# A new order of the half step on all engines, in smaller pieces, with the loops written out

### What is the reference?

```python
def ffn(x):                                   # weights: int32 / 127, hidden size 768
    return (silu(x @ wg.T) * (x @ wu.T)) @ wd.T

def ssm(x):                                   # inner size 512, state size 128
    x_in, z = split(x @ in_proj_w.T)
    xc = causal_conv(x_in, conv_w, taps=4) + conv_b
    dt_r, Bm, _ = split(xc @ x_proj_w.T, [16, 144])
    delta = clip(softplus(dt_r @ dt_proj_w.T + dt_proj_b), 0.001, 0.1)
    A_bar = exp(delta * A);  B_bar = (A_bar - 1) / A * Bm
    hs = scan(h = A_bar * h + B_bar)           # along the tokens
    return ((hs @ C_proj_w.T + xc * D) * silu(z)) @ out_proj_w.T

x = x + 0.5 * ffn(layernorm(x));  x = x + ssm(layernorm(x));  x = x + 0.5 * ffn(layernorm(x))
```

### What was edited?

TensorE's order is now a list of single products (`iz0`, `gate3`, `up3`), single blocks of tokens (`down01`) and half turns (`turn0`, two of four transposed blocks), and the products of the two halves of the input projection (`ix` and `iz`) are interleaved with each other and with those of C. Half step 0 follows the same list. The other engines follow in an order of the same fineness: VectorE issues single taps of the convolution, single normalised blocks and single statistics between other work. The first tap of the convolution with its bias moves from VectorE, which read the scaled copy in SBUF, to ScalarE, which reads the PSUM bank of the product (`conv_begin`), so ScalarE reads that bank twice. The hardware loops of all engines are gone and the half steps 1 to 8 are written out. In the excerpt, the removed lines of ScalarE's and VectorE's old `half` are not shown, since they stand in the kernel before; GpSimd's order changes likewise.

```diff
-LOOPS = STEPS - 1
...
+ORDER = (("iz0", "B"), ("ix0", "B"), ("ix1", "B"), ("iz1", "B"), ("ix2", "B"), ("turn0", "C"), ("turn1", "C"),
+         ("ix3", "B"), ("iz2", "B"), ("gate0", "C"), ("up0", "C"), ("gate1", "C"), ("up1", "C"),
+         ("gate2", "C"), ("iz3", "B"), ("up2", "C"), ("gate3", "C"), ("up3", "C"), ("gate4", "C"),
+         ("up4", "C"), ("gate5", "C"), ("up5", "C"), ("xp0", "B"), ("turn0", "A"), ("xp1", "B"),
+         ("down00", "C"), ("down01", "C"), ("turn1", "A"), ("down10", "C"), ("down11", "C"), ("gate0", "A"),
+         ("up0", "A"), ("gate1", "A"), ("up1", "A"), ("gate2", "A"), ("up2", "A"), ("gate3", "A"),
+         ("up3", "A"), ("gate4", "A"), ("up4", "A"), ("gate5", "A"), ("cp0", "B"), ("up5", "A"), ("cp1", "B"),
+         ("cp2", "B"), ("cp3", "B"), ("down00", "A"), ("down01", "A"), ("down10", "A"), ("down11", "A"),
+         ("out00", "B"), ("out01", "B"), ("out10", "B"), ("turn0", "Bnext"), ("turn1", "Bnext"),
+         ("out11", "B"))
+
+
 def tensor_order(h):
...
-    if h == 0:
-        steps = [("ix", "B"), ("iz", "B"), ("gu1", "A"), ("xp", "B"), ("gu2", "A"), ("cp", "B"), ("down", "A")]
-    else:
-        steps = [("ix", "B"), ("turn", "C"), ("iz", "B"), ("gu0", "C"), ("gu1", "C"), ("gu2", "C"),
-                 ("xp", "B"), ("turn", "A"), ("down", "C"), ("gu0", "A"), ("gu1", "A"), ("gu2", "A"),
-                 ("cp", "B"), ("down", "A")]
-    steps += [("out0", "B"), ("out1", "B"), ("turn", "Bnext"), ("out2", "B")]
-    return [(what, part, h) for what, part in steps if has("A" if part == "Bnext" else part, h)]
...
+    done = tensor_order(-1) if h == 0 else ()
+    return [(what, part, h) for what, part in ORDER
+            if has("A" if part == "Bnext" else part, h) and (what, part, h) not in done]
...
+            def conv_begin(g, chunks):
+
+                wait(act, yu_half, IC * g.index(-1))
+                for m in chunks:
+                    bank, uses = g.bank(f"ix{m}")
+                    act.wait_ge(q_full[bank], uses)
+                    act.activation(XC[g.b][:, m, :], q[bank][:, :], ACT.Identity, bias=CB[:, m:m + 1],
+                                   scale=RW3[:, m:m + 1]).then_inc(xc_begun, 1)
...
             def half(g):
+                B, C, A = g.has("B"), g.has("C"), g.has("A")
+                ahead, prior = Half(g.h + 1), Half(g.h - 1)
+                if B:
+                    conv_begin(g, (0,))
+                    conv_in(g, (0,))
+                    silu_z(g, (0,))
+                    conv_begin(g, (1,))
+                    conv_in(g, (1,))
+                    conv_begin(g, (2,))
                     conv_high(g, (0,))
+                if C:
+                    norm_hi(g, "C", (0, 1))
+                if B:
+                    silu_z(g, (1,))
+                    conv_in(g, (2,))
+                    conv_begin(g, (3,))
+                    conv_in(g, (3,))
+                    silu_z(g, (2,))
+                if C:
+                    gate(g, "C", (0,))
+                    hidden_high(g, "C", (0,))
+                    gate(g, "C", (1, 2))
+                    hidden_high(g, "C", (1,))
+                if B:
+                    silu_z(g, (3,))
+                    conv_high(g, (1,))
+                if C:
+                    gate(g, "C", (3,))
+                    hidden_high(g, "C", (2,))
+                    gate(g, "C", (4,))
+                if B:
+                    conv_high(g, (2, 3))
+                if C:
+                    hidden_high(g, "C", (3,))
+                    gate(g, "C", (5,))
+                    hidden_high(g, "C", (4,))
+                if B:
+                    act.preload_act_table_set("natural_log_exp_and_others")
+                    softplus_exp(g)
+                if C:
+                    hidden_high(g, "C", (5,))
+                if B:
+                    softplus_log(g)
+                    decay_relu(g)
+                    decay_exp(g)
+                    table(ACT.Silu, 4)
+                if A and g.h > 0:
+                    norm_hi(g, "A", (0, 1))
+                    gate(g, "A", (0,))
+                if B:
+                    input_in(g)
+                if A and g.h > 0:
+                    gate(g, "A", (1,))
+                    hidden_high(g, "A", (0,))
+                if A:
+                    gate(g, "A", (2,))
+                if A and g.h > 0:
+                    hidden_high(g, "A", (1,))
+                if A:
+                    gate(g, "A", (3,))
+                    hidden_high(g, "A", (2,))
+                    gate(g, "A", (4,))
+                    hidden_high(g, "A", (3,))
+                    gate(g, "A", (5,))
+                    hidden_high(g, "A", (4, 5))
+                    norm_hi(g, "Bnext", (0, 1))
 
...
-                    if k == TAPS - 1:
+                    if k == TAPS - 2:
+                        dve.wait_ge(xc_begun, IC * g.index() + m + 1)
                         dve.wait_ge(xi_ready, IC * g.index() + m + 1)
-                        dve.tensor_scalar(XC[s][:, m, :], XI[s][:, m, k:k + TILE], CW[:, m, k:k + 1],
-                                          CB[:, m:m + 1], ALU.mult, ALU.add).then_inc(conv_step, 1)
                     else:
-                        dve.wait_ge(conv_step, TAPS * (IC * g.index() + m) + TAPS - 1 - k)
-                        dve.scalar_tensor_tensor(out=XC[s][:, m, :], in0=XI[s][:, m, k:k + TILE],
-                                                 scalar=CW[:, m, k:k + 1], in1=XC[s][:, m, :],
-                                                 op0=ALU.mult, op1=ALU.add).then_inc(conv_step, 1)
-                if m == IC - 1 and taps[-1] == 0:
-
-                    dve.wait_ge(conv_step, TAPS * IC * g.index(1))
-                    dve.tensor_copy(XI[s][:, :, 0:TAPS - 1], XI[s][:, :, TILE:TILE + TAPS - 1])\
-                        .then_inc(xi_free, 1)
...
+                dve.tensor_tensor(RW3[:, :], CW[:, :, TAPS - 1], RIV[:, 0:IC], ALU.mult).then_inc(const_ready, 1)
...
                 B, C, A = g.has("B"), g.has("C"), g.has("A")
+                ahead, prior = Half(g.h + 1), Half(g.h - 1)
+                if prior.has("B"):
+                    residual(prior, "B", 1)
+                if C:
+                    stats(g, "C", (2, 3))
                     variance(g, "C")
+                if A and g.h > 0:
+                    stats(g, "A", (1, 2))
+                if C:
+                    normalize(g, "C", (0,))
+                if B:
+                    conv(g, 0, (2,))
+                if C:
+                    normalize(g, "C", (1,))
+                if B:
+                    conv(g, 0, (1,))
+                if C:
+                    normalize(g, "C", (2, 3))
+                if B:
+                    conv(g, 0, (0,))
+                    conv(g, 1, (2,))
+                if prior.has("B"):
+                    carry(prior)
+                if A and g.h > 0:
+                    stats(g, "A", (3,))
+                if C:
+                    norm_lo(g, "C", (0, 1))
+                if B:
+                    conv(g, 1, (1,))
+                if A and g.h > 0:
+                    variance(g, "A")
+                if B:
+                    conv(g, 1, (0,))
+                    conv(g, 2, (2,))
                 if C:
                     hidden(g, "C", (0,))
                 if B:
+                    conv(g, 2, (1,))
                 if C:
                     hidden(g, "C", (1,))
                 if B:
+                    conv(g, 2, (0,))
+                    conv(g, 3, (2,))
+                if C:
+                    hidden(g, "C", (2, 3))
                 if B:
                     conv(g, 3, (1, 0))
                 if A and g.h > 0:
+                    normalize(g, "A", (0,))
                 if C:
                     hidden(g, "C", (4,))
                 if A and g.h > 0:
+                    normalize(g, "A", (1,))
+                if B:
+                    delta_in(g)
                 if C:
                     hidden(g, "C", (5,))
                 if A and g.h > 0:
+                    normalize(g, "A", (2,))
+                if B:
                     if g.h == 0:
+                        decay_rate()
+                        decay_series()
                         decay_finish()
                     delta(g)
                 if A and g.h > 0:
+                    normalize(g, "A", (3,))
+                    norm_lo(g, "A", (0, 1))
+                if B:
+                    series(g, (0, 1, 2, 3))
+                    decay_out(g)
                 if A and g.h > 0:
                     hidden(g, "A", (0,))
                 if B:
+                    input_out(g)
+                if A and g.h > 0:
+                    hidden(g, "A", (1,))
+                if A:
+                    hidden(g, "A", (2, 3))
+                if B:
                     scan(g)
+                if A:
+                    hidden(g, "A", (4,))
+                if C:
                     residual(g, "C", 0)
```

(145 more changed lines are left out.)

341 lines of the change are left out of this document (120 added, 221 removed).

### What did one profiled run look like?

How to read it: one execution, slowest core, us unless ns; L and a number is a source line. 1 busy time by engine, 2 the same in 40 slices (tenths; PEclk the granted TensorE clock), 3 DMA queues, 4 the chain that set the end, 5 groups by cost and what they waited for, 6 DMA issues and landing times.

```text
span 568.8 us, 8689 instructions
## 1 busy us (share of the span) xinstructions
PE 511.2 (90%) x2705; PEld 297.9 (52%) x2705; DVE 439.5 (77%) x896; ACT 263.9 (46%) x449; POOL 227.5 (40%) x192
## 2 busy tenths in 40 slices
PE   3779978989999899888999899988999899998776
PEld 3346426636484357535484366535485366645434
DVE  5886897898768975798768986698868985797442
ACT  5374642456416471356506562355605563356032
POOL 2320246163623726053532817144441827153323
PEclk9969979999999999999999999999999999999979
DMA  9301000000200010000200011000200000000101
GB/s 303 89 1 39 2 0 2 0 2 3 75 2 1 1 61 17 3 2 2 75 2 1 1 39 39 3 2 1 76 2 1 1 20 21 1 1 3 37 1 38
DMA packets 14577, 13.80 MB, mean 24 GB/s; under 512 B 2592, under 2 KB 13856, under 8 KB 14512
## 3 DMA queue, kind: packets, MB, share of 16 engines
q1 hardware_dynamic: 13696, 12.12, 6.9%
q10 hardware_dynamic: 816, 0.79, 0.4%
HBM read 8.71 MB, written 4.19 MB: 23 GB/s over the span
## 4 chain that ended last, share of the span: by engine, by line
PE 31%; issue 30%; POOL 18%; DVE 17%; ACT 2%; DMA 1%; POOLq 1%; DVEq 0%; ACTq 0%
PE q L1259 17%; PE dp L1259 10%; POOL hl L418 6%; POOL xcl L425 4%; POOL yu L433 4%; DVE xn L706 3%; DVE h L728 3%; PE tp L1170 2%; DVE xc L756 2%; POOL rs_A L404 1%; POOL rs_C L404 1%; DVE yu L822 1%; DMA xpre<-in_L_attn_x_dram 1%; PE q L1170 1%; DVE xl L715 1%
## 5 line engine op out<-in xcount | busy, mean ns | idle before, releaser
L418 POOL TENSOR_TENSOR hl<-h,hh 128x512 f16<-128x512 f32 x96 | 119.2, 1249 | 111.1 <-ACT hh L548 110.1
L756 DVE SCALAR_TENSOR_TENSOR xc<-xi,cw,xc 128x512 f32<-128x512 f32 x96 | 93.5, 974 | 2.9
L728 DVE SCALAR_TENSOR_TENSOR h<-sg,hsm,q 128x512 f32<-128x512 f32 x96 | 70.7, 742 | 27.1 <-PE q L1259 14.4
L425 POOL TENSOR_TENSOR xcl<-xc,xch 128x512 f16<-128x512 f32 x32 | 43.9, 1383 | 90.2 <-ACT xch L563 90.2
L548 ACT ACTIVATE hh<-h 128x512 f16<-128x512 f32 x96 | 60.0, 625 | 42.1 <-DVE h L728 41.5
L533 ACT ACTIVATE xh<-tp 128x512 f16<-128x512 f32 x48 | 25.9, 592 | 114.5 <-PE tp L1170 114.1
L1259 PE MATMUL q<-xh,wu 128*128 128x512 f16 x192 | 57.8, 383 | 21.2 <-DVE h L728 19.3
L544 ACT ACTIVATE sg<-q 128x512 f32<-128x512 f32 x96 | 56.6, 589 | 28.3 <-PE q L1259 28.3
L1259 PE MATMUL dp<-wo,yu 128*128 128x256 f32 x256 | 58.6, 381 | 1.5 <-POOL yu L433 1.5
L1259 PE MATMUL q<-xh,wg 128*128 128x512 f16 x192 | 57.5, 381 | 2.6 <-DVE xl L715 2.0
L1259 PE MATMUL q<-xl,wg 128*128 128x512 f16 x192 | 57.8, 382 | 0.0
(11 more groups left out here) (177 smaller groups left out, 772.6 us busy)
## 6 DMA issues: line engine op xcount, KB each, us to landing
xpre<-in_L_attn_x_dram SPq DMA_DIRECT2D x8, 512.0 KB, 4.3
out_dram<-x SPq DMA_DIRECT2D x16, 256.0 KB, 2.2
xc<-in_L_attn_in_proj_w_dram SPq DMA_DIRECT2D x1, 1024.0 KB, 11.1
hl<-in_L_ffn_w_up_dram ACTq DMA_DIRECT2D x3, 256.0 KB, 5.9
hh<-in_L_ffn_w_gate_dram SPq DMA_DIRECT2D x3, 256.0 KB, 6.6
hh<-in_L_ffn_w_down_dram SPq DMA_DIRECT2D x1, 768.0 KB, 8.5
yu<-n_L_attn_out_proj_w_dram SPq DMA_DIRECT2D x1, 512.0 KB, 4.9
yu<-in_L_attn_x_proj_w_dram SPq DMA_DIRECT2D x1, 256.0 KB, 11.4
```

Source lines behind the costliest of these rows:

```text
L418: pool.tensor_tensor(HL[g.f][:, c, :], H[:, j, :], HH[g.f][:, c, :], ALU.subtract)\
L425: pool.tensor_tensor(XCL[:, m, :], XC[g.b][:, m, :], XCH[:, m, :], ALU.subtract)\
L728: dve.scalar_tensor_tensor(out=H[:, first % 3, :], in0=SG[:, first % 2, :], scalar=HSM[:, c:c + 1], in1=q[bank][:, :], op0=ALU.mult, op1=A ...
L756: dve.scalar_tensor_tensor(out=XC[s][:, m, :], in0=XI[s][:, m, k:k + TILE], scalar=CW[:, m, k:k + 1], in1=XC[s][:, m, :], op0=ALU.mult, op ...
```

### How long did it take before?

| | before |
|---|---|
| device time, median of 3 | 574.15 us |
| the profiled execution: time, span | 570.68 us, 568.8 us |
| TensorE matmul busy | 511.2 us, 90% |
| VectorE busy | 439.5 us, 77% |
| ScalarE busy | 263.9 us, 46% |
| GpSimd busy | 227.5 us, 40% |
| from 289 to 352 us: TensorE, VectorE, ScalarE, GpSimd busy | 60.42, 51.48, 30.50, 28.08 of 63 us |
| granted TensorE clock from 0 to 87, 87 to 480, 545 to 569 us | 0.90, 1.00, 0.91 of full speed |

### Did it help?

Faster: a run takes 4.6% less time than it did.

The changed kernel takes 547.63 us, the median of 4 runs (547.54 to 549.36), beside 574.19 us for the kernel before (574.11 to 575.7, 4 runs): a ratio of 0.9539, with a 95% interval of 0.9514 to 0.9563, or 26.6 us less. The profiled execution has a span of 545.8 us.

A forecast was written before the change was run, and what follows sets the result against it. TensorE was taken to bound the kernel, busy 511.2 of 568.8 us, so only its idle time could shrink. About 7 us from written-out loops and 7 us from order sum to 14 us, giving 560 us, between 550 and 573 us.

The forecast's parts named there:

- That TensorE bounds the kernel: Whole kernel: TensorE is busy 511.2 of 568.8 us and loses no product, so only its idle time can shrink.
- the most that order and loops could give: TensorE's waits in the middle, about 3.6 us per half step, make at most some 25 us over seven half steps.
- The loops' share: Loop ends: 3.2 us each at three to four boundaries, partly overlapping other waits; written-out loops give about 7 us.
- the second term: Order and moved first taps (2.3 us per half step off VectorE), less ScalarE waits: net 1 us in seven half steps, 7 us.
- all sixteen taps: In C, VectorE is the late engine because the convolution's sixteen taps lie between the gated products.
- That the moved tap takes work off the path: In C, four first taps of 0.563 us leave late VectorE, 2.3 us per half step.
- The expected waits of a few tenths: Half step's start: ScalarE makes two reads of each x product while TensorE makes one in 1.3 us; waits of a few tenths.
- The interleaved products: Z products, single turns and `iz3` give TensorE other work where it waited; counted within the net 7 us.
- That nothing changes in half step 0: Half step 0: x projection directly follows the input projection and waits for the convolution; displaced products follow; nothing counted.
- The strongest way to the other side: ScalarE's fixed bank-release order adds 3 us of waits in each of seven half steps: 581 us; slower overall given 0.13.

### Why was the prediction wrong?

The forecast was faster, 560 us between 550 and 573 us; measured were 547.6 us. The direction was right, and the gain was nearly twice the 14 us forecast: 26.6 us by the medians, 23.1 us by the profiled executions, which had nearly the same clock.

That TensorE bounds the kernel, and that its waits are what can shrink, held: its 2705 matmuls are the same, and 18.8 of the 23.0 us by which the span shrank (568.8 to 545.8 us) are time without a matmul; the other 4.2 us are busy time, whose ends are modelled. The forecast put the most that order and loops could give at some 25 us, from two half steps' waits, and took 14 us of it. The kernel got most of it: TensorE's waits for VectorE's gated product (silu of one product times the other, which frees that one's PSUM bank) fell from 19.3 us in 17 waits to 1.6 us in one.

The loops' share held in its size. It was put at 7 us, from distances of the same gated product of 66.4 us over a loop's end and 63.2 us within the body. With the loops alone written out all distances in their stretch were 63.1 us, 6.8 us less over five half steps, and the kernel took 566.0 us, a ratio of 0.9887 (0.9808 to 0.9965). The count behind it was off and there luck helped: the forecast had the 3.2 us at three to four boundaries and took some off for overlap, but they were paid at the two jumps back, and there in full.

The step that failed is the second term: order and the moved tap together, "1 us off each of seven half steps, 7 us". It measured 16.4 us by the scans of the profiled executions, one scan in each half step: 12.8 us in five half steps of the middle beside the kernel with only its loops written out, 5.6 us in the last distance and 2.0 us lost in the first. By the medians' ratios it is 20.0 us (0.0348 of 574.2 us), with a wide interval, and at nearly one mean clock, 0.982 and 0.981, it is some 15 us (562.7 to 547.6 us). So it is 15 to 20 us, more than twice the 7 us. The term was sized from VectorE's four first taps of 0.563 us, less a guess for new waits on ScalarE, as if VectorE were late because it had too much to do. It was late because what it did was stretched. Its other taps took 974 ns on average, but 751 ns when GpSimd read nothing beside them. The view of before that gave the 0.563 us, groups of instructions from 223 to 355 us, also had the other taps (busy us, mean ns), and the forecast never asked why their mean was so long:

```profile
L756 DVE SCALAR_TENSOR_TENSOR xc<-xi,cw,xc 128x512 f32<-128x512 f32 x24 | 24.2, 1009 | 0.7
```

Nor did all sixteen taps lie between the gated products of C, as the forecast had it: in the trace of before, from 310 to 320 us, it was one first tap of 0.72 us and five others of 6.4 us together.

The main cause of the outcome is this: in the old order the taps that lay between the gated products met GpSimd's subtractions, and each such meeting made a tap of 0.75 us one of up to 1.6 us. When GpSimd filled its tiles without reading anything, in the old order and with the first tap on VectorE, the waits for the gated product fell from 16.7 to 0.7 us and the kernel took 540.6 us instead of 566.0 us. With two fills, nearly as long as the subtraction, it still took 545.2 us, so that about 21 of the 25.5 us are the reads' and the rest GpSimd's duration. The change keeps the reads and moves the taps: they lie ahead of the subtractions or in the gaps between them. Five taps still lie among C's gated products in a half step of the middle, but they take 3.7 us for 6.4 us; the mean of all is 772 ns for 974, and 21.3 us of VectorE's time are saved beside the moved tap.

That the moved tap takes work off the path was wrong in the old order. With the loops written out and the first tap on ScalarE, but the old order, the kernel took 568.7 us beside 566.0 us without the move. Three of the four first taps of a half step were ahead of the first gated product, where VectorE then sat idle 1.77 us, and two taps behind it still took 3.22 us. With the new order the move was worth 7.7 us (555.3 to 547.6 us), 3.4 us of it in five half steps of the middle.

The expected waits of a few tenths at the start of the half step, where ScalarE reads each x product twice, did not show: between 140 and 450 us TensorE waits 1.0 us in all, and that is for VectorE's normalised blocks. The interleaved products did give TensorE other work: with all x products first and all z products after them, in the otherwise changed kernel, it took 554.7 us, and TensorE's transposes (the turns) waited for those blocks in 11 places instead of 4. That nothing changes in half step 0 held by the scans: its scan starts at 86.4 us for 86.6 us.

The strongest way to the other side, 3 us of new waits in each half step because ScalarE would release banks late, did not come about.

What stays open is how the 15 to 20 us divide between VectorE's order, GpSimd's and the fine order of TensorE's later part. The runs show that neither the tap without the order nor VectorE's order without TensorE's front brings it all; VectorE's order was not run alone. That the new order gains by keeping the taps clear of the reads, and not also by something else, rests on those five taps and on the old order gaining as much (25.5 us) once the reads were gone; the new order without reads was not run.

### What carries over to other kernels?

When a group's mean lies above what its shape takes elsewhere in the same trace, look at which of its instructions are long and what another engine does beside them, before counting instructions; here 223 ns on each of 96 instructions (974 less 751) came to more than 32 whole instructions of 569 ns. Place VectorE instructions with two SBUF inputs where GpSimd does not read; the gated product, with one input in PSUM, kept its 742 ns beside GpSimd's reads. Work taken off an engine with a fixed order counts only where that engine is late: the same move was worth nothing in one order and 3.4 to 7.7 us in another.

### What did the runs show of the hardware?

The scan, which also has two SBUF inputs, got longer where it was moved to: 1.28 us in every half step before, 1.90 us in the middle half steps of the changed kernel. Its row there starts at 327.42 us. The chain of waits of the changed kernel, 260 to 330 us (start, duration), has a subtraction ahead of it:

```profile
327.08 1.17 POOL hl L406
328.24 0.01 DVEq L175
328.25 1.07 DVE hs L843
```

The subtraction that began 0.34 us before the scan ends at 328.25 us, and the scan at 329.32 us, 1.07 us later. A scan that waited for the subtraction, with some 0.2 us of its 1.28 us done meanwhile, would look so; a tap of the kernel before that started 0.36 us into a subtraction likewise ended 0.55 us after it, and takes 0.75 us alone. The scan was not tried alone.

The fills did not stretch the taps, yet A's normalisation stayed longer beside them: a block with one SBUF tensor took 769 ns before, 537 ns with one fill in place of each subtraction, 734 ns with two fills, and the same shape in C took 408 or 409 ns in all of them. The first tap on VectorE, also with one SBUF tensor, took 569 ns before and 632 and 630 ns beside the fills. The Trainium skill (SBUF — State Buffer, Who interferes with whom) says that such an instruction can run in a two-port mode, which contends with GpSimd also where that only writes; the numbers agree with it, but no run here set this block alone beside a fill.
